# Attention softmax stage: single-bank work in a bank of its own, and narrow chunks of the row maxima packed into one slot

## What was changed

1. Units `mt`, `ot`, `tt` and `wo`, which fill one bank or less, leave the ring of three pair slots. They get the bank aux1, as a ring with one place: each waits until the one before it in that ring has been taken. The pair ring holds all other units.
2. The value products of both halves of the heads now use aux0. The first product of a half waits for ScalarE's copy of the half before it, where it waited for the one two back.
3. In chunks 128 keys wide four pairs of heads, and in chunks 256 wide two, share one slot: their score matmuls go side by side, each mask matmul covers all of them by a broadcast operand, and one reduce writes all their maxima. 384 and 512 wide chunks stay as they were. Of 192 `max` units a batch, 152 are left.
4. With fewer units the backward placement in `softmax_events` starts each tile's maxima later. Counted from the code, 47 units of a batch stood ahead of the first `exp` before, and 19 do after.

```diff
+SINGLES = ("mt", "ot", "tt", "wo")
+    rings = {"pair": [], "single": []}
     def unit(who, kind, *args):
         count[who] += 1
-        units.append(dict(kind=kind, args=args, who=who, order=count[who], k=len(units), slot=len(units) % NPAIR))
+        ring = "single" if kind in SINGLES else "pair"
+        mine = rings[ring]
+        back = 1 if ring == "single" else NPAIR
+        before = mine[-back] if len(mine) >= back else None
+        units.append(dict(kind=kind, args=args, who=who, order=count[who], k=len(units), ring=ring,
+                          slot=len(mine) % back, before=before))
+        mine.append(units[-1])
...
+def width(qt, c):
+    return min(CH, (qt + 1) * P - c * CH)
+def packed(qt, c):
+    return CH // width(qt, c) if CH % width(qt, c) == 0 else 1
...
-        us = [("mt", qt)] + [("max", qt, c, g) for c in reversed(range(qt // TPC + 1)) for g in reversed(range(G))]
+        us = [("mt", qt)] + [("max", qt, c, g) for c in reversed(range(qt // TPC + 1))
+                             for g in reversed(range(0, G, packed(qt, c)))]
...
+        single = aux[1][:, :].unsqueeze(1)
+        def place_of(u):
+            return single if u["ring"] == "single" else pair[u["slot"]]
...
-                        eng.activation(otS[:, half, :], aux[half][:, :], ACT.Copy).then_inc(ot_ready, 1)
+                        eng.activation(otS[:, half, :], aux[0][:, :], ACT.Copy).then_inc(ot_ready, 1)
...
             def room(u):
-                if u["k"] >= NPAIR:
-                    eng.wait_ge(*took_at(units[u["k"] - NPAIR]))
+                if u["before"]:
+                    eng.wait_ge(*took_at(u["before"]))
...
-                if kt == 0 and qt * 2 + half >= 2:
-                    eng.wait_ge(ot_ready, (b * NT + qt) * 2 + half - 1)
+                if kt == 0 and qt * 2 + half >= 1:
+                    eng.wait_ge(ot_ready, (b * NT + qt) * 2 + half)
...
-                    for i, mine in enumerate(HEADS):
-                        mm = eng.matmul(bank[:, i, 0:w], qs[mine, qt // 2 % NQS, g, qt % 2 * P:(qt % 2 + 1) * P],
-                                        kst[qt // 2][mine, c * CH:c * CH + w], start=True, stop=not diag)
+                    n = packed(qt, c)
+                    for a in range(n):
+                        for i, mine in enumerate(HEADS):
+                            mm = eng.matmul(bank[:, i, a * w:(a + 1) * w],
+                                            qs[mine, qt // 2 % NQS, g + a, qt % 2 * P:(qt % 2 + 1) * P],
+                                            kst[qt // 2][mine, c * CH:c * CH + w], start=(a == 0),
+                                            stop=not diag and a == n - 1, skip_group_check=n > 1)
                     if diag:
+                        last = [bank[:, i, 0:n * w].rearrange("p (a w) -> p a w", a=n) for i in range(2)]
                         for i, mine in enumerate(HEADS):
-                            eng.matmul(bank[:, i, w - P:w], lower[mine, :], after_q[mine, :], start=False, stop=False)
+                            eng.matmul(last[i][:, :, w - P:w], lower[mine, :],
+                                       after_q[mine, :].unsqueeze(1).to_broadcast([HP, n, P]), start=False, stop=False,
+                                       skip_group_check=n > 1)
                         for i, mine in enumerate(HEADS):
-                            mm = eng.matmul(bank[:, i, w - HP:w], upper[mine, :], after_q[mine, 0:HP],
-                                            start=False, stop=True)
+                            mm = eng.matmul(last[i][:, :, w - HP:w], upper[mine, :],
+                                            after_q[mine, 0:HP].unsqueeze(1).to_broadcast([HP, n, HP]),
+                                            start=False, stop=True, skip_group_check=n > 1)
...
-                    o = o.rearrange("p (j g) -> p j g", j=2)[:, :, g]
-                    eng.tensor_reduce(o, bank[:, :, 0:w], AX.X, ALU.max, negate=True).then_inc(dve_took, 1)
+                    n = packed(qt, c)
+                    o = o.rearrange("p (j g) -> p j g", j=2)[:, :, g:g + n]
+                    eng.tensor_reduce(o, bank[:, :, 0:n * w].rearrange("p j (a w) -> p j a w", a=n), AX.X, ALU.max,
+                                      negate=True).then_inc(dve_took, 1)
```

More of the change, by code:

```diff
@@ L514, in last_max @@
         def last_max(b, qt):
-            return unit_of["max", b, qt, qt // TPC, G - 1]
+            return unit_of["max", b, qt, qt // TPC, G - packed(qt, qt // TPC)]
         first_max = {}
@@ L731, in _ @@
                 u = e[1]
-                kind, args, bank = u["kind"], u["args"], pair[u["slot"]]
+                kind, args, bank = u["kind"], u["args"], place_of(u)
                 if kind in ("turn", "sig", "rT", "out", "q", "k", "v", "exp", "tt"):
@@ L823, in weigh @@
                     eng.wait_ge(xa_added, n - 1)
+                elif b > 0 and m == 0:
+                    eng.wait_ge(ot_ready, 2 * NT * b)
                 elif b > 0:
-                    eng.wait_ge(ot_ready, 2 * NT * b)
+                    eng.wait_ge(*took_at(unit_of["wo", b - 1, NT - 1]))
                 for t in range(TPC * c, TPC * c + TPC):
@@ L842, in pv @@
                         j = 2 * gp + i
-                        mm = eng.matmul(aux[half][j * QR:(j + 1) * QR, :], vb[:, kt, :],
+                        mm = eng.matmul(aux[0][j * QR:(j + 1) * QR, :], vb[:, kt, :],
                                         pb[:, exp_index[u["k"]] % NPB, i, :], start=(kt == 0), stop=(kt == qt),
@@ L941, in _ @@
                     _, qt, c, g = args
-                    w = min(CH, (qt + 1) * P - c * CH)
+                    w = width(qt, c)
                     diag = c == qt // TPC
@@ L947, in _ @@
                         eng.wait_ge(stack_moved[qt // 2], 16 * 28 * (b + 1))
-                    for i, mine in enumerate(HEADS):
-                        mm = eng.matmul(bank[:, i, 0:w], qs[mine, qt // 2 % NQS, g, qt % 2 * P:(qt % 2 + 1) * P],
-                                        kst[qt // 2][mine, c * CH:c * CH + w], start=True, stop=not diag)
+                    n = packed(qt, c)
[5 more added lines that the diff above has]
+                                            stop=not diag and a == n - 1, skip_group_check=n > 1)
                     if diag:
+                        last = [bank[:, i, 0:n * w].rearrange("p (a w) -> p a w", a=n) for i in range(2)]
                         for i, mine in enumerate(HEADS):
-                            eng.matmul(bank[:, i, w - P:w], lower[mine, :], after_q[mine, :], start=False, stop=False)
+                            eng.matmul(last[i][:, :, w - P:w], lower[mine, :],
+                                       after_q[mine, :].unsqueeze(1).to_broadcast([HP, n, P]), start=False, stop=False,
+                                       skip_group_check=n > 1)
                         for i, mine in enumerate(HEADS):
-                            mm = eng.matmul(bank[:, i, w - HP:w], upper[mine, :], after_q[mine, 0:HP],
-                                            start=False, stop=True)
+                            mm = eng.matmul(last[i][:, :, w - HP:w], upper[mine, :],
+                                            after_q[mine, 0:HP].unsqueeze(1).to_broadcast([HP, n, HP]),
+                                            start=False, stop=True, skip_group_check=n > 1)
                 elif kind == "mt":
                     _, qt = args
+                    if qt == 0:
+                        eng.wait_ge(xa_added, HA * NC * (b + 1))
                     if qt < TPC:
@@ L1195, in _ @@
                         eng.wait_ge(filled, unit_of["mt", b, qt - 2]["k"] + 1)
-                    o = o.rearrange("p (j g) -> p j g", j=2)[:, :, g]
-                    eng.tensor_reduce(o, bank[:, :, 0:w], AX.X, ALU.max, negate=True).then_inc(dve_took, 1)
-                    if c == qt // TPC and g == G - 1 and qt >= TPC:
+                    n = packed(qt, c)
+                    o = o.rearrange("p (j g) -> p j g", j=2)[:, :, g:g + n]
+                    eng.tensor_reduce(o, bank[:, :, 0:n * w].rearrange("p j (a w) -> p j a w", a=n), AX.X, ALU.max,
+                                      negate=True).then_inc(dve_took, 1)
+                    if u is last_max(b, qt) and qt >= TPC:
                         eng.wait_ge(*took_at(u))
```

## What the kernel has to compute

```python
qkv = hidden_states @ Wqkv
q = qkv[..., :nH * d].reshape(B, S, nH, d)        # nH = 32, d = 16
k = qkv[..., nH * d:nH * d + d]
v = qkv[..., nH * d + d:]
scores = jnp.einsum('bqhd,bkd->bhqk', q, k) * scale
scores = jnp.where(causal, scores + slopes * (pos_k - pos_q), NEG_INF)
probs = jax.nn.softmax(scores, axis=-1)
attn = jnp.einsum('bhqk,bkd->bqhd', probs, v).reshape(B, S, H)
x = x + attn @ Wo
```

## Baseline

| | |
|---|---|
| median of 3 runs | 1136.51 us (1132.03 to 1139.67) |
| profiled execution, its time and its span | 1142.31 us, 1140.6 us |
| mean granted TensorE clock | 0.857 |
| TensorE busy | 978.0 us (86%), 5951 matmuls |
| VectorE busy | 632.3 us (55%) |
| ScalarE busy | 455.1 us (40%) |
| chain that ended last | PE 62%, DVE 12%, issue 11%, ACT 10% |

### Its profile

One profiled execution on the slowest core, in us unless ns is written; L12 is line 12 of the kernel. 1 busy time (PEld: TensorE's weight loads), 2 busy tenths in 40 slices (PEclk: granted clock), 3 DMA queues, 4 the chain that ended last, 5 costly groups with the idle time before them and its releaser, 6 DMA issues.

```text
span 1140.6 us, 14705 instructions
## 1 busy us (share of the span) xinstructions
PE 978.0 (86%) x5951; PEld 521.9 (46%) x5951; DVE 632.3 (55%) x965; ACT 455.1 (40%) x548; POOL 122.1 (11%) x165
## 2 busy tenths in 40 slices
PE   3899988898888989898868998899998888989975
PEld 2676744643433333433645674545433333334433
DVE  5523534887485768533344253539874776683323
ACT  2334122034555565556423422210545564656631
POOL 4421201100000000200504102010000000001020
PEclk9889879678999989888887896885899999988886
DMA  8000016140040000002020000442200300000100
GB/s 228 1 1 1 1 22 103 29 73 2 1 72 6 1 2 1 3 6 69 1 74 1 1 1 1 72 77 43 37 1 15 62 2 1 2 3 1 37 1 37
DMA packets 36732, 31.05 MB, mean 27 GB/s; under 512 B 9765, under 2 KB 31281, under 8 KB 36602
## 3 DMA queue, kind: packets, MB, share of 16 engines
q1 hardware_dynamic: 30464, 25.71, 11.9%
q10 hardware_dynamic: 6202, 4.42, 1.5%
HBM read 8.61 MB, written 4.19 MB: 11 GB/s over the span
## 4 chain that ended last, share of the span: by engine, by line
PE 62%; DVE 12%; issue 11%; ACT 10%; POOL 2%; DMA 1%; ACTq 1%; DVEq 0%; POOLq 0%
PE aux L843 12%; PE pair L973 9%; ACT pb L798 8%; PE pair L949 6%; PE pair L888 6%; PE pair L999 6%; PE pair L919 5%; PE aux L829 4%; PE pair L927 3%; DVE xn L1077 2%; DVE nmx L1197 2%; PE pair L897 2%; DVE st L1108 2%; PE pair L989 1%; DVE mx L1197 1%
## 5 line engine op out<-in xcount | busy, mean ns | idle before, releaser
L798 ACT ACTIVATE pb<-pair 128x1024 f32<-128x1024 f32 x288 | 288.9, 1024 | 282.5 <-PE pair L973 161.0
L1197 DVE TENSOR_REDUCE mx<-pair 128x2 f32<-128x1024 f32 (+3 forms) x256 | 249.5, 1020 | 63.3 <-PE pair L955 37.4
L949 PE MATMUL pair<-kst_all,qs 64*128 64x512 f32 (+3 forms) x768 | 178.8, 471 | 11.6 <-DVE nmx L1197 3.8
L973 PE MATMUL pair<-qs,kst_all 64*128 64x512 f32 x576 | 141.6, 506 | 34.8 <-ACT pb L798 33.0
L843 PE MATMUL aux<-pb,vb 128*32 128x512 f32 x1152 | 164.3, 644 | 0.0
L973 PEld LDWEIGHTS pair<-qs,kst_all 64*128 64x128 f32 x576 | 54.8, 195 | 143.0 <-ACT pb L798 69.4
L949 PEld LDWEIGHTS pair<-kst_all,qs 64*128 64x128 f32 x768 | 83.5, 214 | 53.6 <-DVE mx L1197 19.0
L1197 DVE TENSOR_REDUCE nmx<-pair 128x2 f32<-128x256 f32 (+3 forms) x128 | 97.6, 818 | 8.0 <-PE pair L955 6.9
L637 POOL TENSOR_TENSOR rstd<-ve,neghalf 128x4 f32<-128x4 f32 x16 | 16.2, 1014 | 801.5 <-DVE ve L1070 801.5
L888 PE MATMUL pair<-work,xnT 128*128 128x512 f32 (+1 forms) x192 | 79.3, 562 | 3.7 <-DVE work L1116 3.5
L927 PE MATMUL pair<-xnT,wqkv 128*128 128x512 f32 x128 | 71.4, 722 | 4.9 <-ACT xnT L739 4.9
(11 more groups left out here) (142 smaller groups left out, 942.4 us busy)
## 6 DMA issues: line engine op xcount, KB each, us to landing
qs<-qT_hi SPq DMA_DIRECT2D x128, 64.0 KB, 2.4
x<-in_L_attn_a_x_dram SPq DMA_DIRECT2D x8, 512.0 KB, 3.7
qs<-narrow SPq DMA_DIRECT2D x32, 128.0 KB, 4.7
out_dram<-x SPq DMA_DIRECT2D x8, 512.0 KB, 2.9
qs<-q_early SPq DMA_DIRECT2D x32, 64.0 KB, 2.4
qs<-h_split SPq DMA_DIRECT2D x32, 64.0 KB, 2.4
signs<-in_L_ffn_weight_dram ACTq DMA_DIRECT2D x1, 1024.0 KB, 7.3
wqkv<-in_L_attn_b_Wqkv_dram ACTq DMA_DIRECT2D x8, 128.0 KB, 5.2
```

Of the source, the lines that this page charges most:

```text
L798: eng.activation(pb[:, n % NPB, :, :], bank[:, :, :], ACT.Exp).then_inc(act_took, 1)
L949: mm = eng.matmul(bank[:, i, 0:w], qs[mine, qt // 2 % NQS, g, qt % 2 * P:(qt % 2 + 1) * P], kst[qt // 2][mine, c * CH:c * CH + w], start=T ...
L973: mm = eng.matmul(bank[:, i, :], kst[qt // 2][mine, kt * P:(kt + 1) * P], qs[mine, qt // 2 % NQS, g:g + GQ, qt % 2 * P:(qt % 2 + 1) * P], ...
L1197: eng.tensor_reduce(o, bank[:, :, 0:w], AX.X, ALU.max, negate=True).then_inc(dve_took, 1)
```

## Timing with the edit

Change in run time: -2.4%.

| | before | after |
|---|---|---|
| median, us | 1134.27 (1131.6 to 1139.67) | 1108.14 (1106.8 to 1110.84) |
| ratio | | 0.9757, 95% interval 0.9721 to 0.9792 |
| span of the profiled execution, us | 1140.6 | 1107.5 |
| mean granted TensorE clock | 0.857 | 0.92 |
| matmuls | 5951 | 5631 |

The account below looks back on a forecast made before the run. VectorE was taken to bound the softmax stages before the first exponent, TensorE after it. Placement 20 + masks 32 - moved TensorE work 12 + waits 5, less some 5 hidden, gave 40 us off: 1097 us, 1070 to 1124 in 8 of 10.

Parts of the forecast that it names:

- the two large terms: Softmax stages, both batches: fewer mask matmuls save 32 us; units moved out of the opening give 20 us, 12 cancelled.
- a term of 5 us: Waits: single-bank units behind reduces and held slots go, new queueing in single banks comes; net 5 us gained.
- Mask matmuls, forecast at 32 us with 5 of them hidden: TensorE in softmax stages: packed chunks need fewer masks, 19 us at 128 wide, 13 at 256; some 5 us were hidden.
- The later placement, forecast at +20 us and 12 back: 28 units a batch leave the VectorE-bound opening, 20 us in all; their TensorE time moves along and cancels 12.
- The first step of that term: Opening before the first exponent: 19 units left take about 22 us where 47 took 33, about 10 us a batch.
- The step that failed: After the first exponent: the moved units' VectorE work, about 10 us a batch, fits beside TensorE's.
- the forecast's own prices: A unit's four masks cost about 0.48 us; packed units' masks about 0.72 us at 128 wide, 0.55 at 256.
- The rings, forecast at 5 us: Single-bank units and value products: waits for room and held slots go, new queueing comes; net 5 us gained.
- The waits named for them: Single-bank units stood behind reduces for room, 15.7 and 11.2 us in the two largest rows, and held slots exponents wanted.
- The strongest case against the change: One-place rings: TensorE waits about 1 us at 80 single-bank units and 32 half starts; near 1160 us; slower over 1%: 0.07.

## Looking back

### Why the total was near and the terms were not

The forecast was 40 us off from 1136.5 us, to 1097 us, with a range of 1070 to 1124. Measured were 26 to 28 us off (by the medians or the ratio), 1108.14 us. The direction held and the size was too large by nearly half. Behind the total, the two large terms were wrong (masks in size, placement in sign), and the largest part of the gain had no term, so that the total came near is in good part luck: errors on both sides made up for one another. What the experiments give instead is about 25 us from the sharing of slots, 9 from the rings and 9 lost by the later placement.

**The main cause.** Narrow chunks that share a slot let TensorE run on. With that part alone, with rings, placement and number of mask matmuls as before, the kernel took 1109.71 us against 1134.88, ratio 0.9788 (0.9744 to 0.9832): 25 us. A second pair of kernels says the same: with the new rings and the order of before in both, sharing (and masks for several pairs at once) took the kernel from 1127.41 to 1099.51 us. Per query tile, the gain of the sharing alone over a kernel with unpacked maxima at the same clock lies where narrow chunks stand: 4.4 us in tile 3 and 3.4 in tile 4, a batch. In tile 4 TensorE's busy time is the same, 33.4 and 33.1 us, and its idle time falls from 5.5 to 2.4. With three slots and the order exponent, maximum, exponent, maximum, maximum, every second exponent fell on the slot of the exponent before it and waited 0.71 us for ScalarE to read it; over tiles 3 and 4 that wait fell from 8.0 to 2.9 us. Over the whole kernel that row is 33.0 us before and 22.0 with this part alone; in the full change it is 32.0 again, as the new rings add about 10 us to it (33.0 to 43.4 with the rings alone). The 11 us are thus under half of the 25; 5 came in the openings (34.1 to 31.8 us each), where VectorE was busy for 32.14 us before and for 29.79 after, and the rest was not split further. The profile before had the row. The prediction did speak of slots that exponents wanted, but blamed the single-bank units for it, within a term of 5 us. The Trainium skill, Perfetto Trace Analysis, section Optimization Strategy, says that the same gap repeating on the engine that should be saturated can mean too few buffers for the next tile. The 0.71 us at every second exponent agrees, with the slots of the ring as the buffers.

**Mask matmuls, forecast at 32 us with 5 of them hidden.** Mis-sized. With every pair's masks put back in the shared slots the kernel took 1113.35 us (ratio 0.9814, 0.9771 to 0.9858) against 1108.14 for the change (0.9757, 0.9721 to 0.9792): 5 us, with intervals that overlap. In the trace the first batch shows no difference at all, and the 4.5 us of the second stand where that kernel's granted clock was lower (0.92 and not 1.00 around tile 4). The busy time of these matmuls did fall by 36.8 us. But 28.5 of those came with as many matmuls as before, from 123.6 to 95.1 us (with the rings alone, at the higher clock, it was still 123.4), as masks of one slot stand next to one another and overlap; only 8.3 us came from having fewer. Busy time over count, 133 ns in a unit by itself, was not what one of them costs in a row. (By the forecast's own prices a packed 256 wide unit's masks are 0.57 us and not 0.55, which changes next to nothing.) The Trainium skill, TensorE: Matmul & The Clock Gate, section Step-by-step: what each phase is for, says that the drain of one matmul overlaps the fill of the next and that weight loads are pulled ahead. The trace agrees that neighbours overlap: of 512 mask matmuls of 128 columns one lasted 263 ns and took 133 ns of busy time in units by themselves, and 239 and 100 ns side by side in shared slots.

**The later placement, forecast at +20 us and 12 back, so 8 gained.** Wrong in its sign. With the placement of before and all else of the change the kernel took 1099.51 us, ratio 0.9674 (0.964 to 0.9708), 8.6 us less than the change. The first step of that term was right: the opening fell from 34 to 24.9 us. The step that failed is that the moved work fits beside TensorE's later. Each tile's maxima now stand at three to a group right up to the tile that needs them. In tile 4 VectorE has 33.01 us of work in 41.6 us, where the placement of before gives it 24.19 in 34.7. Of the 6.9 us between them 2.9 are TensorE's own moved work, and its idle time is 6.0 us and not 2.0: 2.1 more for the tile's last reduces, 2.0 more for slots that ScalarE had not read. To the end of tile 7's sums, over both batches, the traces show 3 of the 9 us (635.9 against 632.7 us). Another 6 stand in the stretch from there to the second batch's copy of values, which the placement does not touch: 216.9 against 210.7 us, at a granted clock of 0.87 against 0.90 in nearly all of it; ahead of the first stage and behind the second, some 4 us go the other way. Whether the 6 us between the stages follow from the placement or from the execution is open: this stretch took 210.7 to 217.3 us in the traces of the seven kernels other than before. So by the times the placement costs more than it gains, but of its 9 us only the 3 are shown in the stage itself.

**The transposes of the maxima.** No term either. They follow the tile's last reduce directly, that reduce is wider in packed tiles, and TensorE idled 34.5 us there instead of 16.9 (22.1 with the placement of before). Holding them back until behind the next value product took the idle time to 17.8 us and brought both batches 5.6 us ahead by tile 5, 1.3 of them by a higher clock; the kernel took 1101.71 us (ratio 0.9701, 0.9642 to 0.976), which by itself does not stand clear of the change.

**The rings, forecast at 5 us.** Right in sign, and somewhat small: alone they took the kernel from 1136.24 to 1127.41 us, ratio 0.9919 (0.9891 to 0.9947). The waits named for them were not where the gain lay. The 15.7 and 11.2 us of waits behind reduces were those of weight loads at `ot` and `wo`. TensorE's matmuls idled only 1.6 and 1.8 us there, and for copies of ScalarE, and in the change these weight loads still wait 10.1 us for reduces and 10.8 us for ScalarE. The strongest case against the change, a microsecond of wait at each of 80 single-bank units and 32 starts, did not come: waits for the copy in front of a half's first product are 2.2 us in all. Its sum was off too: more than 100 us of waits less 65 of gain end above 1171 us and not near 1160. What makes the 9 us of the rings was not taken apart.

### What to carry to other kernels

Count units, not only work: where engines pass results through a ring of few slots, a unit with little in it costs a whole slot, and what matters is how many units stand between two long readers of one ring. Look early at a small wait that repeats on the bounding engine. Here it pointed at the part of the change that brought 25 us, though the row itself fell by only 11, while busy time over count told of 32 us that were mostly not to be had. And when work is moved out of a stretch bound by one engine, check each stretch that it moves into for the load of that same engine, and for what directly follows its last piece.

### What the hardware showed beside that

In the opening of the kernel before, TensorE was busy 9.39 of 10 us with 99 matmuls, and its granted clock was 0.50, the lower level of 1.2 GHz; the first exponent began at 236.4 us, and the clock was still 0.50 from 230 to 240 us and 0.79 from 240 to 250. And TensorE's granted clock differed between traces where the instructions were the same: 377 matmuls around tile 6 took 57.25 us at a mean of 0.88 and 52.38 at 0.95, which is as much as some of the parts measured here. A tile-by-tile table needs the clock beside it.
